# Cross-attention on eight cores: the split of each next query weight moved from steps 7 and 2 to steps 5 and 6

**Trace summary.** The page is one execution under the profiler, slowest core; times in us unless marked ns, Lnnn a source line. Parts: engine busy times, 40 slices in busy tenths (PEclk is TensorE's granted clock), DMA queues, the critical chain, the costliest instruction groups (busy, mean ns, idle before and its releaser), DMA issues.

```text
span 375.7 us, 5213 instructions; the slowest of 8 cores (373.2 to 375.7 us)
## 1 busy us (share of the span) xinstructions
PE 355.7 (95%) x1850; PEld 220.7 (59%) x1850; DVE 298.1 (79%) x441; ACT 204.6 (54%) x364; POOL 234.5 (62%) x93
## 2 busy tenths in 40 slices
PE   1989999999999999999999999999999999999992
PEld 1868899875465446546544563664434333578882
DVE  2567559986969997997999799797896639994984
ACT  4566575225665666666566666466664877530000
POOL 0000510000999999999999999999979949950000
PEclk9999999999999999999999999999999999999998
DMA  6999688300400310130040021002593410000131
GB/s 189 275 305 295 201 212 176 107 4 16 127 2 0 86 58 2 38 102 3 1 132 12 1 51 36 0 16 70 154 310 154 161 66 2 0 0 2 56 113 56
DMA packets 15741, 33.73 MB, mean 90 GB/s; under 512 B 3296, under 2 KB 4832, under 8 KB 15456
## 3 DMA queue, kind: packets, MB, share of 16 engines
q1 hardware_dynamic: 15712, 33.38, 30.1%
HBM read 22.75 MB, written 2.10 MB: 66 GB/s over the span
## 4 chain that ended last, share of the span: by engine, by line
PE 69%; DVE 18%; issue 5%; DMA 3%; SPq 2%; ACT 1%; DVEq 0%
PE sc_q L429 14%; PE sc_k L483 13%; PE out_misc L494 11%; DVE junk L847 8%; PE out_misc L388 8%; PE sc_q L574 4%; DMA x_raw<-xT 3%; PE sc_k L454 3%; PE out_misc L454 3%; PE sc_k L574 3%; PE sc_k L388 2%; PE out_misc L574 2%; PE sc_q L403 2%; DVE wo_hi L897 2%; PE out_misc L507 1%
## 5 line engine op out<-in xcount | busy, mean ns | idle before, releaser
L772 POOL TENSOR_TENSOR probs<-probs 128x1024 f32<-128x1024 f32 x84 | 215.1, 2582 | 58.1 <-PE out_misc L494 53.0
L697 ACT ACTIVATE probs<-sc_k 128x512 f32<-128x512 f32 x236 | 128.4, 597 | 76.6 <-PE sc_k L483 75.0
L847 DVE CUSTOM_DVE_ANT_0 junk<-sc_q,mask_q 128x1024 bf16<-128x1024 f32 x122 | 145.8, 1219 | 29.4 <-PE sc_q L429 28.2
L483 PE MATMUL sc_k<-q_stack,k_stack 98*128 98x512 f32 x236 | 83.9, 432 | 0.5 <-ACT probs L697 0.5
L429 PE MATMUL sc_q<-k_stack,q_stack 96*128 96x512 f32 x256 | 77.4, 401 | 3.0 <-DVE row_max L847 1.6
L483 PEld LDWEIGHTS sc_k<-q_stack,k_stack 98*128 98x128 f32 x236 | 39.8, 189 | 60.2 <-ACT probs L697 53.3
L494 PE MATMUL out_misc<-probs,v_sb 128*32 128x512 f32 x512 | 68.2, 604 | 0.1
L429 PEld LDWEIGHTS sc_q<-k_stack,q_stack 96*128 96x128 f32 x256 | 45.7, 189 | 17.9 <-DVE row_max L847 6.0
L763 POOL MEMSET k_stack<- 2x8192 f32 x1 | 6.9, 6936 | 41.0 <-DVE wv_lo L825 41.0
L888 DVE TENSOR_TENSOR probs<-probs 128x1024 f32<-128x1024 f32 x14 | 26.8, 1920 | 2.9 <-PE out_misc L494 2.9
L494 PEld LDWEIGHTS out_misc<-probs,v_sb 128*32 128x32 f32 x512 | 10.1, 108 | 20.4 <-issue 19.6
(11 more groups left out here) (110 smaller groups left out, 475.1 us busy)
## 6 DMA issues: line engine op xcount, KB each, us to landing
ctx_raw<-ctxT SPq DMA_DIRECT2D x16, 256.0 KB, 8.6
wq_raw<-wq SPq DMA_DIRECT2D x8, 512.0 KB, 3.5
q_stack<-q_out_hi SPq DMA_DIRECT2D x64, 64.0 KB, 2.0
wo_raw<-wo SPq DMA_DIRECT2D x8, 512.0 KB, 10.2
x_raw<-xT SPq DMA_DIRECT2D x4, 512.0 KB, 11.7
mask_q<-mask SPq DMA_DIRECT2D x4, 512.0 KB, 8.7
q_stack<-q_out_lo SPq DMA_DIRECT2D x32, 64.0 KB, 2.0
x_res<-x_rows SPq DMA_DIRECT2D x1, 2048.0 KB, 9.7
```

The source lines that it names most:

```text
L483: nc.tensor.matmul(k_bank(x, s, h), k_stack[0:R, x, s * P:(s + 1) * P], q_stack[x % 3][0:R, h], start=True, stop=True).then_inc(k_scored, 1)
L697: nc.scalar.activation(probs[:, s, h], k_bank(x, s, h), ACT.Exp).then_inc(exp_done, 1)
L772: nc.gpsimd.tensor_tensor(flat(to)[:, cols], flat(tile)[:, cols], flat(to)[:, cols], ALU.add).then_inc(key_added, 1)
L847: nc.vector.tensor_tensor_reduce(out=(early_junk if early and r % 2 else junk[r % 2])[:], in0=sc_q[r % 2][:], in1=mask_q[:, t], scale=1.0, ...
```

**Starting point.**

| | before |
|---|---|
| time, median of 3 runs | 377.43 us (376.91 to 394.3) |
| profiled execution: its time, span of its slowest core | 378.31 us, 375.7 us |
| spans of the eight cores | 373.2 to 375.7 us |
| granted clock, mean of each core | 0.994 to 0.997 |
| TensorE matmul busy | 355.7 us (95%) |
| VectorE busy | 298.1 us (79%) |
| ScalarE busy | 204.6 us (54%) |
| GpSimd busy | 234.5 us (62%) |
| shares of the chain that ended last | TensorE 69%, VectorE 18%, issue 5% |

**Reference program.**

```python
q = hidden_state @ Wq + bq            # 32 heads of 32, in 8 groups of 4
k = encoder_hidden_state @ Wk + bk    # 8 key/value heads
v = encoder_hidden_state @ Wv + bv
scores = jnp.einsum('bkgld,bksd->bkgls', q, k) * scale + mask
attn = jax.nn.softmax(scores, axis=-1)
out = jnp.einsum('bkgls,bksd->bkgld', attn, v)
x = out.transpose(...).reshape(b, l, H) @ Wo + bo + hidden_state
return (x - mu) * jax.lax.rsqrt(var + EPS) * gamma + beta
```

**Modification.** The high part of the weight for head x+4 is copied behind step 5 of round x instead of step 7. Its low part is subtracted behind the row maxima of step 6 of the same round, instead of those of step 2 of round x+1. The low part for head 3, whose high part is made ahead of the rounds, stays in step 2 of round 0.

```diff
-Q_OUT_AT, WQ_HI_AT, WQ_LO_AT = 1, 7, 2
+Q_OUT_AT, WQ_HI_AT, WQ_LO_AT = 1, 5, 6
...
                         if s == Q_OUT_AT and x + 2 < NX:
                             q_out(x + 2)
-                        if s == WQ_LO_AT and x + Q_FIRST < NX:
-                            split_wq(x + Q_FIRST)
+                        if (x, s) == (0, 2):
+                            split_wq(Q_FIRST)
+                        if s == WQ_LO_AT and x + Q_FIRST + 1 < NX:
+                            split_wq(x + Q_FIRST + 1)
```

**Estimate beforehand.** The prediction took TensorE, busy nearly throughout, to bound the rounds. From 377.4 us it added 3.4 (ScalarE) and 3.2 (VectorE) and took off 0.7, giving 383.3 us, 1.6% slower; range 379.5 to 386 us.

**After the run.** The kernel now needs 2.9% more time.

| | before | after |
|---|---|---|
| time, median of 10 runs | 377.21 us | 388.29 us |
| ratio of the undisturbed runs, 95% interval | 1 | 1.0288 [1.0273, 1.0302] |
| profiled execution: its time, span of its slowest core | 378.31 us, 375.7 us | 387.41 us, 385.3 us |
| spans of the eight cores | 373.2 to 375.7 us | 382.9 to 385.3 us |
| TensorE matmul busy (core 7 before, core 5 after) | 355.7 us | 360.1 us |

The change made the kernel 2.9% slower, 11.1 us. The medians are over all ten runs, among them three slow ones on either side, with some cores at a lower granted clock; the ratio and its interval leave those out. In the profiled execution the granted clock was full (2.4 GHz) through the rounds on all cores before and on seven of eight after.

A forecast was written before the change was run, and what follows sets the result against it.

The forecast's parts named there:

- ScalarE's copy of the weight's high part in step 5: Before step 6's first exponential: TensorE waits about 1.0 us in rounds 1 to 3, 0.4 us in round 0; 3.4 us.
- VectorE's subtraction for the low part: Behind step 6's rows: first row of step 7 about 1.1 us later, costing 0.8 us in four rounds, 3.2 us.
- Leaving step 2: VectorE reaches step 5 slightly sooner; half of TensorE's 0.34 us idle there saved in four rounds, a 0.7 us gain.
- The step that failed: Only the moved pieces' places in their engines' queues matter: high part 1.06 us on ScalarE, low part 2.48 us on VectorE.
- The way to a clearly slower kernel: VectorE's backlog not absorbed in steps 0 and 1; late rows cost 1.7 us a round, about 387 us; chance 0.28.
- The weight was said to land in time: The raw weight's load still lands in time for its moved split; no time was charged for it.

**Why the prediction was wrong.**

The main cause of the measured 11.1 us is that VectorE's pair addition came to wait for GpSimd. A round takes eight key tiles in its steps 0 to 7. The pair addition sums the exponentials of the last two, in one half in step 7 and one in step 0 of the next round; GpSimd adds up the other tiles in a chain of half-adds, 128x1024 f32 each. An f32 addition of VectorE from two tiles in SBUF and these half-adds take turns: the second to come waits until the first ends. The change moved VectorE's work by up to a microsecond against GpSimd's chain, so that the pair addition started just behind the start of the tenth half-add instead of near the end of the ninth. Both halves of it then took 5.3 to 5.7 us in rounds 1 to 4 instead of 3.6 to 3.9 us, the row maxima of the query scores, which stand behind them in VectorE's order, came late, and TensorE waited for them in step 1 of the next round: 6.6 us over rounds 1 to 5. With the tenth half-add of GpSimd cut to 8 columns in rounds 0 to 4 and nothing else touched, the changed kernel took 382.39 us and the kernel before 377.83 us: 6.5 of the 11.1 us were gone.

Point by point:

- ScalarE's copy of the weight's high part in step 5 was said to hold up the third key score of step 6 by 1.0 us in rounds 1 to 3 and 0.4 us in round 0, together 3.4 us. The mechanism was right, the size somewhat high: it held it up 0.79, 0.92, 0.79 and 0.26 us, together 2.8 us, and with the copy behind step 6 instead the loss was 0.00.
- VectorE's subtraction for the low part was said to make the row maxima of step 7 late, 0.8 us for each of four rounds, 3.2 us. Mis-sized: step 7 lost 0.5 us in all. The low part took 1.5 to 1.9 us in rounds 1 to 3, not the 2.48 us it took in step 2, because its length is its wait for GpSimd plus some 1.1 us. With the high part behind step 6, and so without ScalarE's delay, step 7 did lose 2.8 us.
- Leaving step 2 was said to give back 0.7 us in step 5, where TensorE waits for the low part of a maximum. It gave nothing: TensorE still waits 0.32 us there (0.34 before). That maximum hangs on the last row of step 4. After the change VectorE stood idle 1.55 us before that row (round 2), until TensorE had scored it, so being early gained nothing.
- The step that failed, and decided the result: VectorE's operations were taken as blocks of fixed length, moved about in a queue of their own, and what GpSimd did beside them was left out. A low part cut to 4 columns in rounds 1 to 4, with nothing moved, made the kernel before slower, 384.10 us: without the low part in step 2, GpSimd's chain was not held by 0.8 us, and its tenth half-add started ahead of the pair addition. The high part moved alone took 385.54 us: its wait in step 6 made the pair addition late against the same half-add. Being late costs nothing by itself: with the tenth half-add cut, the pair addition of rounds 1 to 3 started just as late, and step 1 of rounds 2 to 5 lost 0.02 us at most.
- The way to a clearly slower kernel that was named, about 387 us by a backlog on VectorE that is not absorbed in steps 0 and 1, has the right place and nearly the right time. That its time is near is luck, as its reason is not the one shown: round 5 lost 1.55 us behind round 4, in which VectorE had less to do than before.
- The weight was said to land in time for its split still. In the profiled execution it did, but for the slowest core in round 0, where ScalarE waited 0.73 us for it.

The Trainium skill, page "SBUF — State Buffer", sections "Who interferes with whom" and "Summary: rules for kernel authors", says that a VectorE instruction with two SBUF inputs contends with a GpSimd instruction that reads SBUF, and that the second to issue is blocked until the first finishes. The trace agrees: an addition that started 0.33 us ahead of the end of a half-add took 1.41 us, one that started 1.76 us ahead took 2.85 us, and one that met none took 1.21 us.

The sum of the losses on the median core is 9.9 us; the slowest core of the profiled execution lost 12 us over the same intervals. What set it apart stands in round 0. Behind the late weight its low part in step 6 started 0.23 us behind a half-add and took 3.24 us, against 1.74 to 1.77 us on the other cores, and steps 6 and 7 lost 1.1 and 1.6 us instead of 0.3 and 0.1. So the late weight and one more meeting with GpSimd made it the slowest. What is left open is why the weight landed late there, and how often this or the half clock of core 5 sets the time in the runs without a profile.

**What to carry to other kernels.**

Where VectorE combines two f32 tiles in SBUF while GpSimd adds f32 tiles there, as here, a recorded duration of either can be work plus a wait for the other, so compare the minimum and the maximum of one operation before moving it: 1.21 to 2.47 us for the same addition was the sign here. When such an operation is moved, follow the other engine's chain to the next place where the two meet; taking work away can cost time there. Lay the two traces side by side by the instructions of the engine that is the same in both, and see in which step the time goes: here it was one that the change did not touch.

**What the runs showed of the hardware.**

- The held side shows the wait as a longer operation, not as idle time. A half-add of 2.39 us took 3.38 us when it met a pair addition. The pair addition, 1.21 us where GpSimd was done, took up to 3.47 us. A subtraction of 128x4 elements took 1.3 us when a half-add was running.
- Order can turn on hundredths of a microsecond: in the kernel with the high part behind step 6, on one core, VectorE went first where the starts were 0.01 us apart in the records, and 0.18 us behind a half-add of 2.39 us it waited 2.2 us. The cores of that kernel had spans from 379.2 to 384.1 us.
- The row maxima, with one input in PSUM and one in SBUF, did not take part: 1219 ns in the mean before and 1218 after.
- Short waits of TensorE can be followed by a lower clock: on one core of the changed kernel the granted clock fell from full (2.4 GHz) to half (1.2 GHz) behind two idle stretches of 0.63 and 0.41 us, and eight value products that take 1.07 us at the full clock took 1.74 us. Seven cores with the same waits kept the full clock.
